# Layer-norm scales of two norms in one GpSimd chain, and q_norm made by GpSimd, in a cross-attention and FFN kernel

**Profile.** How to read it: one execution, slowest core, us unless ns; L and a number is a source line. 1 busy time by engine, 2 the same in 40 slices (tenths; PEclk the granted TensorE clock), 3 DMA queues, 4 the chain that set the end, 5 groups by cost and what they waited for, 6 DMA issues and landing times.

```text
span 189.2 us, 7456 instructions
## 1 busy us (share of the span) xinstructions
PE 160.7 (85%) x2886; PEld 116.2 (61%) x2886; DVE 164.1 (87%) x348; ACT 151.2 (80%) x311; POOL 128.7 (68%) x261
## 2 busy tenths in 40 slices
PE   3989999999999998899988999998878766653980
PEld 1357888878777786687767778886533322223860
DVE  2579999999999999999999999993337999987893
ACT  3429899999999999898989888878389999519920
POOL 7868769889889889598697986552406676202872
PEclk9999999999999999999999999999999999997567
DMA  4468999586567637454443577100000000000365
GB/s 136 114 132 150 193 118 152 119 128 136 111 131 122 134 74 153 81 94 114 86 73 73 59 87 60 32 2 3 0 0 3 0 2 0 0 0 3 113 182 151
DMA packets 47763, 15.70 MB, mean 83 GB/s; under 512 B 34608, under 2 KB 47728, under 8 KB 47728
## 3 DMA queue, kind: packets, MB, share of 16 engines
q1 hardware_dynamic: 47728, 15.23, 43.2%
HBM read 4.74 MB, written 2.10 MB: 36 GB/s over the span
## 4 chain that ended last, share of the span: by engine, by line
DVE 48%; PE 22%; issue 14%; ACT 9%; DMA 3%; POOL 2%; DVEq 0%; ACTq 0%; POOLq 0%; SPq 0%
DVE neg_max L854 25%; PE psum L641 4%; PE psum L687 4%; DVE attn L866 4%; DVE q_norm L843 4%; PE psum L764 3%; DVE inv_sum L862 3%; PE psum L653 3%; ACT ctx_sb L580 3%; DVE h L929 3%; DVE bn L835 2%; ACT hi L603 2%; DMA stacks<-parts 2%; PE psum L662 2%; DVE h_max L935 2%
## 5 line engine op out<-in xcount | busy, mean ns | idle before, releaser
L854 DVE TENSOR_REDUCE neg_max<-psum 128x4 bf16<-128x512 f32 x128 | 81.7, 680 | 1.9 <-PE psum L653 1.8
L516 ACT ACTIVATE probs<-psum 128x512 f32<-128x512 f32 x128 | 69.9, 595 | 10.6 <-PE psum L662 9.6
L653 PE MATMUL psum<-stacks 32*128 32x128 f16 x512 | 40.7, 216 | 2.0 <-DVE neg_max L854 1.3
L662 PE MATMUL psum<-stacks 32*128 32x128 f16 x512 | 40.4, 216 | 0.0
L641 PE MATMUL psum<-ident_b,neg_max 128*128 128x128 bf16 x512 | 39.4, 220 | 0.1
L687 PE MATMUL psum<-probs,v_pad 128*32 128x128 f32 x1024 | 34.6, 275 | 3.4 <-DVE attn L866 3.2
L641 PEld LDWEIGHTS psum<-ident_b,neg_max 128*128 128x128 bf16 x512 | 31.4, 98 | 7.1 <-DVE neg_max L854 5.6
L653 PEld LDWEIGHTS psum<-stacks 32*128 32x128 f16 x512 | 28.1, 93 | 10.9 <-DVE neg_max L854 2.2
L687 PEld LDWEIGHTS psum<-probs,v_pad 128*32 128x32 f32 x1024 | 26.6, 109 | 7.5 <-issue 5.8
L662 PEld LDWEIGHTS psum<-stacks 32*128 32x128 f16 x512 | 27.8, 93 | 0.2
L438 POOL TENSOR_TENSOR parts<-q_norm,parts 128x256 f16<-128x256 f32 x32 | 21.5, 672 | 1.7 <-ACT parts L544 1.7
(11 more groups left out here) (85 smaller groups left out, 255.5 us busy)
## 6 DMA issues: line engine op xcount, KB each, us to landing
out_dram<-x SPq DMA_DIRECT2D x8, 256.0 KB, 2.3
x_sb<-in_x_dram SPq DMA_DIRECT2D x6, 256.0 KB, 3.0
ctx_sb<-in_ctx_dram SPq DMA_DIRECT2D x6, 256.0 KB, 3.2
x_sb<-in_x_dram SPq DMA_DIRECT2D x4, 128.0 KB, 2.7
ctx_sb<-in_ctx_dram SPq DMA_DIRECT2D x4, 128.0 KB, 2.6
stacks<-parts SPq DMA_TRANSPOSE x32, 3.3
w_dn<-in_L_ffn_w_down_dram SPq DMA_DIRECT2D x1, 176.0 KB, 2.8
w_gu<-in_L_ffn_w_gate_dram SPq DMA_DIRECT2D x1, 128.0 KB, 2.7
```

The source lines that it names most:

```text
L516: act.activation(probs[:, (b - 1) % 2, c % NG, :], col_scores[s % 4], ACT.Exp, scale=SCALE).then_inc(exped, 1)
L653: scored = pe.matmul(row_scores[r % 3][:, t * S:(t + 1) * S], q_stack[group, b % STACKS, t, :], k_stack[group, b % STACKS, t, :], start=Tr ...
L662: turned = pe.matmul(col_scores[s % 4][:, t * S:(t + 1) * S], k_stack[group, (b - 1) % STACKS, t, :], q_stack[group, (b - 1) % STACKS, t, ...
L854: dve.tensor_reduce(neg_max[:, g, :], row_scores[(NG * b + g) % 3].rearrange("q (t k) -> q t k", t=NT), AX.X, ALU.max, negate=True).then_i ...
```

**Timings so far.**

| | us |
|---|---|
| median of 3 runs | 190.16 |
| lowest and highest | 190.05, 191.18 |
| the profiled execution's own time | 191.08 |
| its span in the profile | 189.2 |

**Reference program.**

```python
def _layernorm(x, axis=-1, eps=1e-05):
    m = jnp.mean(x, axis=axis, keepdims=True)
    v = jnp.var(x, axis=axis, keepdims=True)
    return (x - m) / jnp.sqrt(v + eps)

# x, ctx_1024: (32, 128, 128) float32
x = x + _L0_xattn_ref(_layernorm(x), ctx_1024, ctx_1024)   # 16 heads of 8, K = V = ctx_1024
x = x + _L0_ffn_ref(_layernorm(x), L0_ffn_clip_x, L0_ffn_clip_down,
                    L0_ffn_w_gate, L0_ffn_w_up, L0_ffn_w_down)
# ffn: fake-quantise x with a scale from the maximum of the whole tensor; gate and up with
# quantised weights (352 x 128); h = silu(gate) * up, fake-quantised likewise; down (128 x 352)
```

**Patch.**

`q_norm` of batches 0 and 1 stays with DVE, in the prologue; from batch 2 on POOL makes it at the end of its step, as x times scale plus shift. The statistics of both layer norms go to one tile `bn`, and POOL works out scale and shift of both in one chain of four instructions per pair of batches, over up to four columns, in odd steps. The statistics of the first norm are now taken by DVE behind the second row maximum of an odd step, and not at the end of an even one; the pair whose second norm is in the chain is five pairs behind the other. The diff, without the renamed tiles and semaphores:

```diff
@@ -185,8 +182,8 @@
         w_ready = sem("w_ready")
 
         stats1 = sem("stats1")
-        var1 = sem("var1")
-        rstd1_done = sem("rstd1_done")
+        var = sem("var")
+        scales = sem("scales")
         q_normed = sem("q_normed")
         q_hi = sem("q_hi")
         k_hi = sem("k_hi")
@@ -205,8 +202,6 @@
         attn_done = sem("attn_done")
         x1_done = sem("x1_done")
         stats2 = sem("stats2")
-        var2 = sem("var2")
-        rstd2_done = sem("rstd2_done")
         y_done = sem("y_done")
         y_maxed = sem("y_maxed")
 
@@ -253,11 +248,15 @@
 
 
 
-        def norm_pair(b):
-
-            if b == -LEAD:
-                return 1
-            return b // 2 + 3 if b % 2 == 0 and 2 <= b // 2 + 3 < NB // 2 else None
+        NORM_LAG = 5
+
+        def norm_round(b):
+
+            return (b + NORM_LAG) // 2 if b % 2 == 1 else None
+
+        def norm_kinds(c):
+
+            return slice(0 if c < NB // 2 else 1, 2 if c >= NORM_LAG else 1)
 
         def exchanged(n):
 
@@ -384,7 +383,7 @@
             pool.wait_ge(zeroed, 1)
             pool.affine_select(out=ident[:, :], in_=ident[:, :], compare_op=ALU.not_equal, fill=1.0, base=0,
                                pattern=[[-1, P]], channel_multiplier=1).then_inc(consts, 1)
-            pool.memset(minus_half[:, :], -0.5).then_inc(consts, 1)
+            pool.memset(minus_half[:, :, :], -0.5).then_inc(consts, 1)
             pool.memset(round_tile[:, :], ROUND).then_inc(consts, 1)
             pool.memset(ones_tile[:, :], 1.0).then_inc(consts, 1)
             pool.memset(v_pad[:, 1], 0.0).then_inc(zeroed, 1)
@@ -399,14 +398,43 @@
             pool.memset(w_gu[CH[-1]:P, :, NCH - 1, :], 1.0).then_inc(w_filled, 1)
             pool.wait_ge(w_filled, 1)
 
-            def rstd_of(m):
-                if m < NB // 2:
-                    pool.wait_ge(stats1, m + 1)
-                    pool.tensor_scalar(ve1[:, :], bn1[:, m % 2, 2:6:3], 1.0 / D, EPS, ALU.mult,
-                                       ALU.add).then_inc(var1, 1)
-                    pool.wait_ge(var1, m + 1)
-                    wait(pool, q_normed, 2 * (m - 1))
-                    pool.tensor_tensor(rstd1[:, m % 2, :], ve1[:, :], minus_half[:, :], ALU.pow).then_inc(rstd1_done, 1)
+            def scales_of(c):
+
+                kinds = norm_kinds(c)
+                if c < NB // 2:
+                    pool.wait_ge(stats1, c + 1)
+                if c >= NORM_LAG:
+                    pool.wait_ge(stats2, c - NORM_LAG + 1)
+                wait(pool, scales, 2 * c)
+                if c == 0:
+                    pool.tensor_scalar(ve[:, kinds, :], bn[:, 0, kinds, 2:6:3], 1.0 / D, EPS, ALU.mult,
+                                       ALU.add).then_inc(var, 2)
+                    pool.wait_ge(var, 2)
+                    pool.tensor_tensor(rstd[:, 0, kinds, :], ve[:, kinds, :], minus_half[:, kinds, :],
+                                       ALU.pow).then_inc(scales, 2)
+                    return
+                pool.tensor_scalar(ve[:, kinds, :], bn[:, c % 2, kinds, 2:6:3], 1.0 / D, EPS, ALU.mult,
+                                   ALU.add).then_inc(var, 1)
+                pool.tensor_scalar(neg_mean[:, kinds, :], bn[:, c % 2, kinds, 1:5:3], -1.0, 0.0, ALU.mult,
+                                   ALU.add).then_inc(var, 1)
+                pool.wait_ge(var, 2 * c + 2)
+                wait(pool, q_normed, min(2 * (c - 1), NB))
+                wait(pool, y_done, 2 * (c - NORM_LAG - 1))
+                pool.tensor_tensor(rstd[:, c % 2, kinds, :], ve[:, kinds, :], minus_half[:, kinds, :], ALU.pow).then_inc(scales, 1)
+                pool.wait_ge(scales, 2 * c + 1)
+                pool.tensor_tensor(shift[:, c % 2, kinds, :], neg_mean[:, kinds, :], rstd[:, c % 2, kinds, :],
+                                   ALU.mult).then_inc(scales, 1)
+
+            def normalise(a):
+                c = a // 2
+                if 2 <= a < NB:
+                    pool.wait_ge(q_normed, 2)
+                    wait_load(pool, x_in, c)
+                    pool.wait_ge(scales, 2 * c + 2)
+                    wait(pool, q_hi, a - 1)
+                    wait(pool, q_lo, a - 1)
+                    pool.tensor_scalar(q_norm[:, a % 2, :], x_sb[:, a, :], rstd[:, c % 2, 0, a % 2:a % 2 + 1],
+                                       shift[:, c % 2, 0, a % 2:a % 2 + 1], ALU.mult, ALU.add).then_inc(q_normed, 1)
 
             def step(j, p):
 
@@ -434,6 +462,7 @@
                         ctx_sb[:, v, :].rearrange("k (n d) -> k n d", d=DK),
                         ones_tile[:, 0:D].rearrange("k (n d) -> k n d", d=DK), ALU.mult).then_inc(v_padded, 1)
                 if exists(ja, pa, NB):
+                    pool.wait_ge(q_normed, a + 1)
                     pool.wait_ge(q_hi, a + 1)
                     pool.tensor_tensor(
                         q_parts[:, a % PBUF, :, 2:4, :],
@@ -450,23 +479,12 @@
                     pool.memset(gu_q[CH[-1]:P, :, NCH - 1, :], 0.0).then_inc(pad_cleared, 1)
                     pool.wait_ge(pad_cleared, 1)
 
-                m = (b - 5) // 2
-                if b % 2 == 1 and 0 <= m < NB // 2:
-                    pool.wait_ge(stats2, m + 1)
-                    pool.tensor_scalar(ve2[:, :], bn2[:, m % 2, 2:6:3], 1.0 / D, EPS, ALU.mult,
-                                       ALU.add).then_inc(var2, 1)
-                    wait(pool, rstd2_done, 2 * m)
-                    pool.tensor_scalar(neg_mean2[:, :], bn2[:, m % 2, 1:5:3], -1.0, 0.0, ALU.mult,
-                                       ALU.add).then_inc(var2, 1)
-                    pool.wait_ge(var2, 2 * m + 2)
-                    wait(pool, y_done, 2 * (m - 1))
-                    pool.tensor_tensor(rstd2[:, m % 2, :], ve2[:, :], minus_half[:, :], ALU.pow).then_inc(rstd2_done, 1)
-                    pool.wait_ge(rstd2_done, 2 * m + 1)
-                    pool.tensor_tensor(shift2[:, m % 2, :], neg_mean2[:, :], rstd2[:, m % 2, :], ALU.mult).then_inc(rstd2_done, 1)
-                if norm_pair(b) is not None:
-                    rstd_of(norm_pair(b))
-
-            rstd_of(0)
+                normalise(b + LEAD + 1)
+                c = norm_round(b)
+                if c is not None and c < NB // 2 + NORM_LAG:
+                    scales_of(c)
+
+            scales_of(0)
             for_batches(pool, step)
 
 
@@ -549,9 +567,10 @@
                 exponential(3)
                 if 0 <= e < NB:
                     m = e // 2
-                    act.wait_ge(rstd2_done, 2 * m + 2)
-                    act.activation(y[:, e, :], x1[:, e, :], ACT.Identity, scale=rstd2[:, m % 2, e % 2:e % 2 + 1],
-                                   bias=shift2[:, m % 2, e % 2:e % 2 + 1]).then_inc(y_done, 1)
+                    c = m + NORM_LAG
+                    act.wait_ge(scales, 2 * c + 2)
+                    act.activation(y[:, e, :], x1[:, e, :], ACT.Identity, scale=rstd[:, c % 2, 1, e % 2:e % 2 + 1],
+                                   bias=shift[:, c % 2, 1, e % 2:e % 2 + 1]).then_inc(y_done, 1)
                 if b == WEIGHTS + 2:
                     act.wait_ge(w_in, 16 * 7)
                     act.activation(e_clip[:, :], clips[:, :], ACT.Exp, scale=-1.0).then_inc(clip_exp, 1)
@@ -829,20 +848,19 @@
                         dve.tensor_scalar(sig_ident[:, n, :], ident[:, :], sig[:, n:n + 1], None,
                                           ALU.mult).then_inc(sig_step, 1)
 
+            def normalise(a):
+                dve.wait_ge(scales, 2)
+                dve.tensor_scalar(q_norm[:, a, :], x_sb[:, a, :], bn[:, 0, 0, 3 * a + 1:3 * a + 2],
+                                  rstd[:, 0, 0, a:a + 1], ALU.subtract, ALU.mult).then_inc(q_normed, 1)
+
             def stats_of(m):
-                wait_load(dve, x_in, m)
-                wait(dve, q_normed, 2 * (m - 1))
-                dve.bn_stats(bn1[:, m % 2, :],
-                             x_sb[:, 2 * m:2 * m + 2, :].rearrange("t b d -> t d b")).then_inc(stats1, 1)
-
-            def normalise(a):
-                m = a // 2
-                if 0 <= a < NB:
-                    dve.wait_ge(rstd1_done, m + 1)
-                    wait(dve, q_lo, a - 1)
-                    dve.tensor_scalar(q_norm[:, a % 2, :], x_sb[:, a, :], bn1[:, m % 2, 3 * (a % 2) + 1:3 * (a % 2) + 2],
-                                      rstd1[:, m % 2, a % 2:a % 2 + 1],
-                                      ALU.subtract, ALU.mult).then_inc(q_normed, 1)
+                if m < NB // 2:
+                    wait_load(dve, x_in, m)
+                    wait(dve, var, 2 * (m - 1))
+                    if m == 2:
+                        dve.wait_ge(q_normed, 2)
+                    dve.bn_stats(bn[:, m % 2, 0, :],
+                                 x_sb[:, 2 * m:2 * m + 2, :].rearrange("t b d -> t d b")).then_inc(stats1, 1)
 
             def step(j, p):
                 b = number(j, p)
@@ -871,8 +889,10 @@
```

(18 more changed lines are left out.)

**Forecast.** It took VectorE to bound attention, with at most 7.8 us to win and GpSimd's room allowing 3.5, up to 5 or 6; expecting 4 us gave 190.2 - 4 = 186.2 us, range 184.0 to 190.2 us.

**After the run.** The kernel now needs 1.5% less time.

The kernel after took 187.80 us, the median of four runs (187.19 to 188.71), against 190.11 us before. The ratio is 0.985, with a 95% interval of 0.981 to 0.989: 2.3 us are gained, where 4 were forecast. The profiled execution, the longest of the four, took 188.71 us, with a span of 186.9 us.

What follows compares the result with a forecast made beforehand.

Steps and rivals of the forecast that it cites:

- VectorE sets the pace before the change, for some 30 steps: Attention: VectorE's row maxima waited only 0.5 us over 110 us, so about 30 batches at 3.7 us follow its step.
- 0.26 us per q_norm are to be won: Attention: 30 of 32 q_norm instructions leave VectorE, each worth 0.26 us, at most 7.8 us.
- GpSimd pays 0.46 us per q_norm and 1.2 us for a power of four columns, and has room: GpSimd in attention: q_norms cost 13 us, merged chains give back 5 to 6, net 7.5 us more work.
- the 3.5 us of room: GpSimd in attention: 11.0 us idle less 7.5 us new work lets the stretch shrink 3.5 us, up to 5 or 6.
- ScalarE and TensorE are close behind, so 4 us of the 7.8 are expected: Attention: GpSimd and VectorE nearly full, ScalarE and TensorE close behind, so 4 us of 7.8 are gained.
- Little change in the prologue: Prologue, ahead of the attention steps: little change in time expected, no size given.
- No change in the FFN: FFN: no change in time expected.
- The way to the other side: Attention: GpSimd paces at 0.65 us per q_norm, 1.7 us per power; about 3 us longer, 193.2 us; slower chance 0.12.

Runs made afterwards that it cites:

- TensorE and GpSimd both made lighter: Kernel after, with 8 of 16 matmuls per step for the negated maxima left out and GpSimd copying 2 of 8 columns per head of v: 185.18 us, ratio 0.970.

**Why the prediction had the right sign and too large a gain.**

The prediction said: VectorE sets the pace, it is rid of 0.26 us per step, GpSimd has room for most of the work, so 4 of a possible 7.8 us are gained. 2.3 us were gained. **The main cause of the measured outcome** is that q_norm left VectorE, which was the pacer in some twenty of the 31 steps from the first batch's division by its sum to the last's, and that TensorE takes over after 0.15 us per step: a pair of steps fell from VectorE's 7.27 us to TensorE's 6.96 us, where VectorE's own work would allow 6.76 us. In the traces, where the reciprocal of that division starts once per step, those twenty steps gained 2.82 us. The eleven other steps, nearly all at TensorE's pace already, gained 0.17 us.

- *VectorE sets the pace before the change, for some 30 steps.* Right for the middle of attention: the chain of waits there held no other engine. With q_norm given back to VectorE and all else of the change kept, the kernel took 195.6 us (192.3 us with q_norm at a better place), with a pair of 7.27 us in the second: the merge and the earlier statistics buy nothing alone. Wrong for the ends, and this is the step that made the forecast too large. That its row maxima waited only 0.5 us in 110 does not make VectorE the pacer everywhere, as two engines can be full at once. From 20 to 27 us TensorE was busy for 7.00 of 7.00 us and the step was 3.48 to 3.49 us; from 109 to 125 us VectorE was busy for 15.73 and TensorE for 15.74 of 16 us, and the chain of waits of the kernel before is TensorE's:

```profile
by line: PE psum L687 26.1%; PE psum L641 25.0%; PE psum L653 15.6%; PE psum L662 9.8%; PE psum L674 9.2%; DVE neg_max L854 8.0%; DVE q_norm L843 3.1%; DVE attn L866 1.9%; issue 1.2%; DVE inv_sum L862 1.1%; DVE dn_q L815 1.0%
```

- *0.26 us per q_norm are to be won.* Right as a bound. With TensorE and GpSimd both made lighter the pair fell to 6.76 us, 0.51 us under 7.27, and the kernel took 185.2 us.
- *GpSimd pays 0.46 us per q_norm and 1.2 us for a power of four columns, and has room.* Right, and a little pessimistic: 0.45 and 1.02 us. Its 11.0 us of waiting for the statistics went to 0.4 us. But it is full: 7.01 us of its own work per pair, which leaves 0.26 us under 7.27, or 3.6 us over 14 pairs (an estimate), close to the 3.5 us of room that the prediction went by. That limit was sound; not all of the pairs were there to be shortened.
- *ScalarE and TensorE are close behind, so 4 us of the 7.8 are expected.* The engine was named but its step was not worked out: half of 7.8 us, over 30 steps, is 0.13 us per step. TensorE's step is 3.48 us, as the first steps before the change show. Between the reciprocals of batches 4 and 14 that makes 34.8 us, and the kernel before took 36.31: 1.51 us could be gained there and were, 0.15 us per step. TensorE's limit lies close to GpSimd's, which the sum went by, so the size per step came out about right: that is luck. The number of steps did not. In the last seven steps TensorE was the pacer already (22.89 us before, 22.94 after), so nothing was left there. With half of the matmuls that carry the maxima left out the pair was 7.00 us, GpSimd's figure, and with three quarters of GpSimd's copy of v left out it was 6.96, TensorE's: each alone holds the other's gain back.
- *Little change in the prologue.* The first reciprocal starts 0.52 us later in this pair of traces, and there the delay comes from TensorE. Ahead of the first scores it runs 22 matmuls of no use to the result. In the timeline before they are

```profile
2.92 6.34 PE L698 MATMUL psum<-ident_b 128*128 128x512 bf16 x22 [2.92 <-POOL v_pad L395]
```

  and after

```profile
2.92 7.60 PE L717 MATMUL psum<-ident_b 128*128 128x512 bf16 x22 [2.92 <-POOL v_pad L394]
```

  so that the first scores start right behind them, at 10.45 us, where they started at 9.94. The length of the 22 is not set by the change: with TensorE and GpSimd both lighter, a kernel with the same prologue, it is 6.22 us, the scores start at 9.96 us and the first reciprocal at 20.57, only 0.26 us later than before the change. ScalarE's waits for q_norm did grow, as the first steps' q_norms now queue on GpSimd behind the splitting of k and q and a chain that has two more instructions; it waited 3.10 us for the third, where the longest such wait before was 1.51 us:

```profile
9.85 0.42 ACT L562 ACTIVATE parts<-q_norm 128x256 f16<-128x256 f32 x1 [3.10 <-POOL q_norm L436]
```

  But up to 20 us the chain of waits after the change holds no q_norm and no such wait, so what this costs is not shown.
- *No change in the FFN.* Right: from the last reciprocal to the end of the span it is 55.7 us before and 55.9 after.
- *The steps in which VectorE prepares the weights* were not singled out. They are VectorE's in both traces (its row maxima alone are over half of either chain from 75 to 108 us), so all 10 x 0.26 us should have been won there; 1.31 us were. The rest went to VectorE's own small work, which met GpSimd's more often. VectorE's rounding of weights before the change:

```profile
93.31 0.48 DVE L802 TENSOR_SCALAR gu_round<-w_gu,gu_inv 128x128 int16<-128x128 f32 x2
...
101.35 0.40 DVE L808 TENSOR_SCALAR dn_round<-w_dn,dn_inv 128x352 int16<-128x352 f32 x1
```

after it:

```profile
91.29 1.13 DVE L821 TENSOR_SCALAR gu_round<-w_gu,gu_inv 128x128 int16<-128x128 f32 x2
...
99.48 0.89 DVE L827 TENSOR_SCALAR dn_round<-w_dn,dn_inv 128x352 int16<-128x352 f32 x1
```

and GpSimd then:

```profile
91.66 0.67 POOL L451 TENSOR_TENSOR parts<-ctx_sb,parts 128x256 f16<-128x256 f32 x1
...
99.50 0.67 POOL L451 TENSOR_TENSOR parts<-ctx_sb,parts 128x256 f16<-128x256 f32 x1 [0.24 <-ACT parts L553]
```

  The two rows are 0.65 + 0.49 = 1.14 us longer, each beside one subtraction of k parts. That this is the 1.3 us which is missing is an account from rows; no run took the collision away from these steps alone.
- *The way to the other side*, GpSimd as the pacer with 0.65 us per q_norm, was near at hand. With q_norm written on GpSimd as VectorE had it, x minus mean, times scale, it took 0.80 us each and the kernel 194.5 us, 1.7% slower than before. With the two chains left apart it took 198.7 us, 4% slower, even in the quick form, x times scale plus shift. What keeps the change on the fast side is the pair of its parts: the quick form needs a shift, and the merge makes the shift nearly free, since the second norm's chain has these instructions anyway and each costs 0.20 us for four columns as for two.

**What to carry to other kernels.**

When work leaves the pacing engine, first count the steps in which it is the pacer, by the chain of waits of each stretch: an engine that hardly waits is not the pacer where a second one is full too. In those steps subtract the work and stop at the next engine's own step, read from a stretch in which that engine sets the pace; a floor named without its number is not in the sum. Work out the receiving engine's step with the instruction in the form it will really have there, as two forms of the same arithmetic can differ there: 0.45 against 0.80 us here. Moving a chain also moves when the engines' SBUF work coincides: look at which instructions will start together.

**What the runs showed of the hardware that was not expected.**

- GpSimd took 0.45 us for a 128x128 float32 `tensor_scalar` with multiply and add by per-partition operands, and 0.79 to 0.80 us for subtract and multiply on the same shape, as means of 26 instructions, each form in two kernels, one with the chains apart and one with them merged. VectorE took 0.34 us for the latter.
- GpSimd's power took 0.70 us for two columns and 1.02 us for four, 0.16 us per further column, while its other small instructions stayed at 0.19 to 0.21 us: merging two chains of four instructions into one saves mainly the fixed part.
- In the kernel with the merged chain and q_norm on VectorE, VectorE's `tensor_scalar` on SBUF took 0.76 in place of 0.34 us when it began together with GpSimd's 0.67 us subtraction, and ended 0.08 us behind it; within a 1.02 us power of GpSimd it took 0.34 us. The Trainium skill, page "SBUF — State Buffer", section "Who interferes with whom", says that a `tensor_scalar` in a two-port mode and a GpSimd instruction contend for one port pair, which the first to issue holds "for the whole instruction" while the other fully blocks. The collision with the subtraction agrees, though starts 0.01 us apart do not tell which was first; the q_norm that ran unhindered from 53.45 to 53.79 us inside the power of 52.98 to 54.00 us does not, so by this trace it matters what the GpSimd instruction does, and not only that one is running.
